# Rotary halves by transfers instead of ScalarE copies, and more idle matmuls in the prologue

**Trace summary.** The page is one execution under the profiler, slowest core; times in us unless marked ns, Lnnn a source line. Parts: engine busy times, 40 slices in busy tenths (PEclk is TensorE's granted clock), DMA queues, the critical chain, the costliest instruction groups (busy, mean ns, idle before and its releaser), DMA issues. The chain is left out here.

```text
span 209.5 us, 3514 instructions; the slowest of 8 cores (205.9 to 209.5 us)
## 1 busy us (share of the span) xinstructions
PE 193.5 (92%) x1293; PEld 125.7 (60%) x1293; DVE 149.6 (71%) x272; ACT 118.0 (56%) x208; POOL 103.1 (49%) x86
## 2 busy tenths in 40 slices
PE   7599989999999999999999999997899899987994
PEld 7467768745544546536464455575886444466993
DVE  3369946686989989979979978477967886026324
ACT  2258796897989676696466564441315376850020
POOL 7233566659476785774957654908030970001000
PEclk9958995999999999999999999999999999999999
DMA  5983265525404350510699900000000000000000
GB/s 93 249 222 73 57 150 116 136 61 120 21 0 105 75 125 6 119 31 7 147 239 305 325 38 0 0 3 0 0 3 0 3 0 0 3 0 3 0 2 13
DMA packets 8189, 14.94 MB, mean 71 GB/s; under 512 B 1931, under 2 KB 3083, under 8 KB 8012
## 3 DMA queue, kind: packets, MB, share of 16 engines
q1 hardware_dynamic: 8172, 14.72, 29.3%
HBM read 8.36 MB, written 0.07 MB: 40 GB/s over the span
## 5 line engine op out<-in xcount | busy, mean ns | idle before, releaser
L1185 ACT ACTIVATE probs<-bank 128x512 f32<-128x512 f32 x64 | 38.1, 599 | 21.8 <-PE bank L547 20.9
L906 DVE TENSOR_REDUCE mneg<-bank 128x1 fp32r<-128x512 f32 x64 | 42.2, 673 | 10.9 <-PE bank L518 10.7
L1300 POOL TENSOR_TENSOR psums<-psums,probs 128x512 f32<-128x512 f32 x32 | 43.4, 1358 | 11.5 <-ACT probs L1185 10.1
L546 PE MATMUL bank<-qaux,khaux 97*128 97x512 f32 x64 | 29.9, 467 | 2.0 <-ACT probs L1185 1.2
L554 PE MATMUL bank<-probs,vst 128*64 128x512 f32 x128 | 30.8, 604 | 0.0
L608 PE MATMUL bank<-onesb 128*128 128x128 bf16 x360 | 26.3, 233 | 1.2 <-DVE onesb L816 1.1
L1300 POOL TENSOR_TENSOR psums<-probs 128x512 f32<-128x512 f32 x16 | 20.4, 1276 | 13.2 <-ACT probs L1185 13.2
L518 PE MATMUL bank<-khaux,qaux 96*128 96x512 f32 x64 | 26.5, 422 | 0.4 <-DVE mneg L906 0.3
L547 PE MATMUL bank<-qfull,klohi 128*128 128x512 f32 x64 | 26.0, 406 | 0.0
L608 PEld LDWEIGHTS bank<-onesb 128*128 128x128 bf16 x360 | 23.6, 106 | 3.2 <-DVE onesb L816 1.1
L546 PEld LDWEIGHTS bank<-qaux,khaux 97*128 97x128 f32 x64 | 12.5, 195 | 20.4 <-issue 14.9
(11 more groups left out here) (194 smaller groups left out, 327.8 us busy)
## 6 DMA issues: line engine op xcount, KB each, us to landing
qfull<-qhi SPq DMA_DIRECT2D x16, 128.0 KB, 2.4
qfull<-qlo SPq DMA_DIRECT2D x16, 128.0 KB, 2.4
warena<-in_w SPq DMA_DIRECT2D x2, 1024.0 KB, 9.6
w2s<-in_w SPq DMA_DIRECT2D x1, 2048.0 KB, 17.2
qaux<-qhi SPq DMA_DIRECT2D x15, 128.0 KB, 2.3
cossin<-in_cos_sin SPq DMA_DIRECT2D x1, 512.0 KB, 7.3
warena<-in_rest_w SPq DMA_DIRECT2D x1, 512.0 KB, 9.1
prepw<-in_prep_w SPq DMA_DIRECT2D x1, 512.0 KB, 10.6
```

The source lines that it names most:

```text
L546: nc.tensor.matmul(STB[t % 2][:], khaux[0:MROW + 1, g, keys], qaux[0:MROW + 1, u], start=True, stop=False)
L906: nc.vector.tensor_reduce(mneg[:, n % 2, t:t + 1], MAXB[t % 2][:], AX.X, ALU.max, negate=True).then_inc(a_mx, 1)
L1185: nc.scalar.activation(probs[:, n % 4, t], STB[t % 2][:], ACT.Exp, scale=HD ** -0.5).then_inc(a_exp, 1)
L1300: ins = nc.gpsimd.tensor_tensor(sums, probs[:, n % 4, 0] if t == 1 else sums, probs[:, n % 4, t], ALU.add)
```

**Old kernel.**

| | us |
|---|---|
| median of 3 runs | 210.51 (210.47 to 210.6) |
| profiled execution | 211.35 |
| its span, slowest core | 209.5 |
| TensorE busy | 193.5 (92%) |
| VectorE busy | 149.6 (71%) |
| ScalarE busy | 118.0 (56%) |
| GpSimd busy | 103.1 (49%) |

**Reference program.**

```python
def _rotate_half(x):
    x1, x2 = (x[..., :x.shape[-1] // 2], x[..., x.shape[-1] // 2:])
    return jnp.concatenate([-x2, x1], axis=-1)
q = (x @ Wq).reshape(b, l, H, HD).transpose(0, 2, 1, 3)
k = (x @ Wk).reshape(b, l, KV, HD).transpose(0, 2, 1, 3)
v = (x @ Wv).reshape(b, l, KV, HD).transpose(0, 2, 1, 3)
q = q * cos + _rotate_half(q) * sin
k = k * cos + _rotate_half(k) * sin
attn = jnp.einsum('bhqd,bhkd->bhqk', q, k) / math.sqrt(HD) + alibi
out = jnp.einsum('bhqk,bhkd->bhqd', jax.nn.softmax(attn, axis=-1), v)
x = x + out.reshape(b, l, H * HD) @ Wo
# then x + cross-attention(layernorm(x)) and x + block(layernorm(x)) with 16 small heads and 8 experts
```

**Modification.** For jobs 4 to 9, ScalarE makes one copy of the whole bank into the job's `qk` buffer ("raw"), and four transfers on SyncE's queue move its blocks of 32 rows into their turned places in `rope_s`. The multiplication by sin and what follows it stand one place later in the plan. On TensorE, 18 and 16 idle matmuls are added ahead of the first transposes, behind the events of the first layer norm, 30 ahead of the projection of job 2, and 26 instead of 14 follow that of job 3.

```diff
@@ -53,6 +53,7 @@
 JOBS = [("q", 0, 0), ("k", 0), ("q", 0, 1), ("q", 1, 0), ("q", 1, 1), ("k", 1), ("q", 2, 0), ("q", 2, 1), ("q", 3, 0), ("q", 3, 1)]
 EARLY = (1, 3)
 TURNED = 2
+BY_DMA = 4
 BLOCKS = len(JOBS) + TURNED
 
 
@@ -100,16 +101,15 @@
     put(1, 1, ("lo", 3))
     put(1, 3, ("prep", 1))
     for i, v in zip(range(4, len(JOBS)), (1, 2, 4, 5, 7, 9)):
-        put(v, 1, ("proj", i, 0), ("swap", i, 0))
-        put(v, 2, ("swap", i, 1))
+        put(v, 1, ("proj", i, 0), ("raw", i))
         put(v, 3, ("cos", i))
-        put(v + 1, 0, ("sin", i))
-        put(v + 1, 1, ("add", i))
-        put(v + 1, 2, ("hi", i))
-        put(v + 1, 3, ("lo", i))
+        put(v + 1, 1, ("sin", i))
+        put(v + 1, 2, ("add", i))
+        put(v + 1, 3, ("hi", i))
+        put(v + 2, 0, ("lo", i))
         if JOBS[i][0] == "k":
-            put(v + 2, 0, ("hi1", i))
-            put(v + 2, 1, ("lo1", i))
+            put(v + 2, 1, ("hi1", i))
+            put(v + 2, 2, ("lo1", i))
 
     for p in range(PAIRS - 2):
         v = 2 * p + 2
@@ -308,9 +308,10 @@
         a_misc = [sem(f"a_misc{n}") for n in range(2)]
         a_mfree = [sem(f"a_mfree{n}") for n in range(2)]
         a_first, a_swap, a_cos, a_sin, a_psin, a_qdirect = (sem(f"a_{n}") for n in ("first", "swap", "cos", "sin", "psin", "qdirect"))
-        a_qk, a_hi, a_khigh = sem("a_qk"), sem("a_hi"), sem("a_khigh")
+        a_qk, a_hi, a_khigh, a_raw = sem("a_qk"), sem("a_hi"), sem("a_khigh"), sem("a_raw")
+        a_turned = [sem(f"a_turned{i}") for i in range(2)]
         a_lo = [sem(f"a_lo{i}") for i in range(len(JOBS))]
-        a_qh, a_q = ([sem(f"{name}{i}") for i in range(len(JOBS))] for name in ("a_qh", "a_q"))
+        a_qh, a_q = ([sem(f"{name}{i}") if JOBS[i][0] == "q" else None for i in range(len(JOBS))] for name in ("a_qh", "a_q"))
         a_qaux = [sem(f"a_qaux{s}") for s in range(2)]
         a_sq, a_mx, a_m, a_mrow = sem("a_sq"), sem("a_mx"), sem("a_m"), sem("a_mrow")
         a_st, a_exp, a_psum = sem("a_st"), sem("a_exp"), sem("a_psum")
@@ -407,21 +408,35 @@
                     half, u = slice(HD * j, HD * j + HD), G * (g % 2) + 2 * p + j
                     sp.dma_start(qfull[HD:P, u].bitcast(F32), qlo[half, i % 2].bitcast(F32)).then_inc(a_q[i], 16)
 
+            def turn_rows(i):
+                sp.wait_ge(a_raw, i - BY_DMA + 1)
+                sp.wait_ge(a_qk, i - 1)
+                for n in range(4):
+                    dst, src = slice(32 * n, 32 * n + 32), slice(32 * (n ^ 1), 32 * (n ^ 1) + 32)
+                    sp.dma_start(rope_s[dst, i % 2], qk[src, i % 2]).then_inc(a_turned[i % 2], 16)
+
             position_rows(0)
             position_rows(1)
             score_operands(0)
             score_operands(job_of(0, 1))
             score_operands(job_of(1, 0))
             sp.dma_start(wos[:], wo_att).then_inc(s_wo, 16)
+            turn_rows(job_of(1, 1))
+            turn_rows(JOBS.index(("k", 1)))
             score_operands(job_of(1, 1))
             for dst, src in ((lncols, ln_cols), (wproj, w_proj), (splitc, split_cols), (gatew, gate_w), (wmv, w_mv)):
                 sp.dma_start(dst[:], src).then_inc(s_later, 16)
             for dst, src in ((box, bo_x), (gateb, gate_b), (eid, expert_id), (mask8, mask)):
                 sp.dma_start(dst[:], src.partition_broadcast(P)).then_inc(s_later, 16)
-            for g in range(2, KV):
-                position_rows(g)
-                for p in range(2):
-                    score_operands(job_of(g, p))
+            position_rows(2)
+            turn_rows(job_of(2, 0))
+            turn_rows(job_of(2, 1))
+            score_operands(job_of(2, 0))
+            score_operands(job_of(2, 1))
+            position_rows(3)
+            for p in range(2):
+                turn_rows(job_of(3, p))
+                score_operands(job_of(3, p))
             sp.wait_ge(a_whi, 2)
             sp.wait_ge(a_wlo, 2)
             for c in range(2):
@@ -481,6 +496,8 @@
                     prep(e[1], take(e)).then_inc(a_misc[turn(e)[0]], 1)
                 elif kind == "proj":
                     i, turned = e[1:]
+                    if i == TURNED:
+                        keep_warm(30, ROWB)
                     pe.wait_ge(a_wlo, 1 if weight_block(i, turned) < 2 * TURNED else 2)
                     if (i, turned) == (0, 0):
                         pe.wait_ge(s_xhi, 1)
@@ -493,7 +510,7 @@
                         ins = nc.tensor.matmul(mb[:], w[:, cols], xT[:], start=(w is wlo), stop=(xT is xlo))
                     ins.then_inc(done, 1)
                     if i == 3:
-                        keep_warm(14, ROWB)
+                        keep_warm(26, ROWB)
                 elif kind == "v":
                     pe.wait_ge(s_wv, 16)
                     pe.wait_ge(s_xnT, 1)
@@ -608,6 +625,10 @@
                     nc.tensor.matmul(idle[:, 0:P], onesb[:], onesb[:], start=True, stop=True)
 
             keep_warm(49, MISC[1])
+            pe.wait_ge(s_stat, 1)
+            keep_warm(18, MISC[1])
+            pe.wait_ge(s_rstd, 1)
+            keep_warm(16, MISC[1])
             pe.wait_ge(s_w[0], 16)
             for t in range(QT):
                 pe.wait_ge(s_nrm, t + 1)
@@ -864,8 +885,11 @@
                         nc.vector.tensor_tensor(rope_c[:, i % 2], early_bank(i, 0)[:], cosT, ALU.mult).then_inc(a_cos, 1)
                         return
                     mb = arrived(("proj", i, 0))
+                    if i >= BY_DMA:
+                        dve.wait_ge(a_raw, i - BY_DMA + 1)
+                    elif i >= TURNED:
+                        dve.wait_ge(a_swap, i - TURNED + 1)
                     if i >= TURNED:
-                        dve.wait_ge(a_swap, i - TURNED + 1)
                         dve.wait_ge(a_qk, i - 1)
                     nc.vector.tensor_tensor(rope_c[:, i % 2], mb[:], cosT, ALU.mult).then_inc(a_mfree[turn(("proj", i, 0))[0]], 1)
                 elif kind == "sin" and e[1] != 2:
@@ -879,6 +903,8 @@
                     else:
                         if i in EARLY:
                             dve.wait_ge(a_swap, i - TURNED + 1)
+                        else:
+                            dve.wait_ge(a_turned[i % 2], 64 * ((i - BY_DMA) // 2 + 1))
                         nc.vector.tensor_tensor(rope_s[:, i % 2], rope_s[:, i % 2], sinT, ALU.mult).then_inc(a_sin, 1)
                 elif kind == "add":
                     i = e[1]
@@ -1149,6 +1175,13 @@
                         ins = nc.scalar.copy(rope_s[dst, i % 2], mb[src, :])
                     if j == 1:
                         ins.then_inc(a_swap, 1)
+                elif kind == "raw":
+                    i = e[1]
+                    b, before = turn(("proj", i, 0))
+                    act.wait_ge(a_misc[b], before + 1)
+                    act.wait_ge(a_lo[i - 2], 2 if JOBS[i - 2][0] == "k" else 1)
+                    act.wait_ge(a_hi, i - 1)
+                    nc.scalar.copy(qk[:, i % 2], MISC[b][:]).then_inc(a_raw, 1)
                 elif kind == "hi":
                     i = e[1]
                     act.wait_ge(a_qk, i + 1)
```

More of the change, by code:

```diff
@@ L330, in decoder_kernel @@
         g_stat, g_rstd, g_nrm, g_pe, g_xT = (sem(f"g_{n}") for n in ("stat", "rstd", "nrm", "pe", "xT"))
-        g_gate, g_diag, g_mask, g_xm = (sem(f"g_{n}") for n in ("gate", "diag", "mask", "xm"))
+        g_diag, g_mask, g_xm = (sem(f"g_{n}") for n in ("diag", "mask", "xm"))
         e_w1, e_w2, e_w2hi, e_w2lo = (sem(f"e_{n}") for n in ("w1", "w2", "w2hi", "w2lo"))
```

**Outcome.** Slower: a run takes 2.6% more time than it did.

The change made the kernel slower: 216.44 us median (215.31 to 217.19) against 210.56 us in the same runs, a ratio of 1.0258 (95% interval 1.0224 to 1.0291). The profiled execution took 216.78 us with a span of 215.0 us on core 0, the slowest. Each ratio is taken over the fast executions and is not the quotient of the two medians, so where the two differ the text gives both.

A forecast was written before the change was run, and what follows sets the result against it. Bounds: TensorE's serial prologue up to about 20 us, much at lower clock; then full TensorE and VectorE in the attention loop. Sum: -2.4 (clock) - 0.5 (ScalarE) + 0.8 (stalls) + 0.7 (idle matmuls) = -1.4 us; 209.1 us, 206.8 to 211.4.

The forecast's parts named there:

- Stalls by transfers: VectorE waiting for turned rows where the queue first waits for another job: 0.8 us charged.
- the ordinary path: Copy to VectorE's operand: transfer lands in about 2.4 us, with queueing some 5 us, inside a head of about 6.7 us.
- the exception: Transfers for which the queue first waits for another job; 0.8 us charged for stalls.
- The kept clock: Prologue up to about 20 us: 34 idle matmuls fill a 2.4 us wait; if clock stays up, 2.4 us gained.
- The other idle matmuls: 12 added behind the early projection take back up to 0.7 us; 30 ahead of the third job cost 1 us if slower.
- The drop after 30 us: Second drop of TensorE's clock, after 30 us: expected to stay.
- ScalarE: 0.5 us forecast: Copies removed for six jobs: 10 us of ScalarE in all, nearly all off the path; 0.5 us gained for early heads.
- The slower outcome: Slow idle matmuls delay transposes 1.3 us, clock drops anyway, 30 more cost 1 us, transfers stall VectorE: about 212.8 us; slower 0.25.
- the slow rate: New idle matmuls ahead of the transposes at 0.110 us each, the rate of the first 49; 34 take 3.7 us.

**Why the prediction was wrong.**

**The main cause.** The kernel became 5.9 us slower because two groups of turned rows (the rotary halves, moved by transfers instead of ScalarE's copies) came late: SyncE's queue is served in order, and in it these transfers stood behind work that they don't depend on. With the rows of the job of head 7 put ahead of the position rows of the last key head, the kernel took 213.23 instead of 216.44 us. With the 512 KB load of the output weights put behind the first two jobs' rows as well, it took 211.05 us, against 210.5 us before the change. These two moves in the queue give back 5.4 of the 5.9 us (4.9 of 5.4 us by the ratios to the kernel before, 1.0258 and 1.0025); without the added idle matmuls they give 5.0 us. In the trace of the change, the rows of the job of head 7 were ready at 77.0 us and were issued from 81.4 us on; VectorE waited 3.0 us for them, TensorE 2.9 us for VectorE, and the granted clock then fell to 0.68 from 90 to 95 us. The Trainium skill, DMA: Bandwidth & Descriptors, section Anatomy of one DMA — SWDGE (gpsimd) path, says of transfers issued by GpSimd that the DMA engines don't wait on semaphores and that a wait happens on the issuing sequencer before dispatch. The trace of SyncE's queue agrees: the position rows were issued at 80.65 us, when head 7's last score was done at 80.62, and the turned rows, ready since 77.0 us, 0.1 us behind them. The load of the output weights costs in another way: about 1 us at the issue and about 1 us at the landing (3.2 to 3.9 us behind it, 2.0 us without).

**Stalls by transfers: 0.8 us forecast, about 5 us measured.** The prediction named the mechanism, a queue that first waits for another job, and sized the ordinary path well (about 5 us from copy to operand forecast; four issues of 0.6 us and a landing of 2.0 us were measured). The step that failed was to give the exception a lump sum instead of walking the queue's order: for each transfer, what stands ahead of it, when that is released, and when its reader comes. The release of the position rows (end of the scores of head 7) and the place of the sin product (in head 8) were both in the code.

**A stall also took the clock.** The prediction saw only VectorE waiting. That stopped TensorE as well, which waits for the row maxima that VectorE takes, and the clock fell behind the stalls: head 9 took 9.0 to 9.5 us on four cores and 7.4 us on the others, and head 3, behind the first stall, 10.0 us on two cores where a third with the same stall and no drop took 8.4 us.

**The kept clock: 2.4 us forecast, nothing measured.** The 34 idle matmuls ahead of the first transposes did what was forecast of them in the change's traced execution: they ran at 0.066 us each and the clock stayed at 1.00 from 10 to 20 us on all cores. (With the queue mended, three cores of the traced execution fell to 0.56 to 0.88 from 11 to 17 us all the same, behind a wait of 1.5 to 2.3 us for VectorE.) But alone they left the time where it was (210.86 us, ratio 1.0005, 0.9983 to 1.0027), and with the other idle matmuls the kernel was slower (212.33 us, 1.0066). Two things were missed. With all the idle matmuls the early projections were done 1.7 us sooner in the mean of the cores (2.4 us on core 5), but the next one waits for weights that GpSimd splits, so that it started 0.4 us sooner (0.7 on core 5) and the first score product 0.05 us (0.35). And the clock then fell in head 1 on six cores instead of four, where it costs about 2 us (8.6 against 6.6 us for that head before the change). The price of 2.4 us was read across cores, from spans and mean clocks; but the two slowest cores had the drop in head 1 as well as the early one, and 2.0 and 2.2 us of the 3.6 and 3.1 us by which they were longer lay in that head (8.6 and 8.8 us against 6.6 on the fastest), so the slope priced the later drop more than the early one.

**The other idle matmuls: 0.7 us forecast for 12, nothing in the sum for 30.** The 12 were sized well: 26 took 1.62 us where 14 had taken 0.95. But these 42 cost about 1.3 us by the runs (ratio 1.0066 with all 76, 1.0005 with the 34 alone); the first score product comes 0.4 us later with them, and the rest of their cost stays open.

**The drop after 30 us would stay.** It did, and in the traces it reached more cores; what was left out is that a clock kept up early does not prevent it.

**ScalarE: 0.5 us forecast.** About right in size. Its busy time fell by 11.5 us, and with the queue mended heads 2 to 9 take 53.4 us instead of 53.7, and head 1 takes 6.2 instead of 6.6 us on cores without a drop. The kernel as a whole was still not faster than before (ratio 1.0025, 1.0004 to 1.0046).

**The slower outcome.** It was priced at 212.8 us and reached 216.4 us: most of it had been put on idle matmuls at the slow rate, which did not come in the traced execution, and only a little on the transfers.

**Still open.** With the transfers in place, the added idle matmuls make the kernel 1.5 to 2 us faster (216.44 against 218.24 us, and 211.05 against 213.23 us with the queue mended), and alone they make it slower (ratio 1.0066). When they are left out of the kernel with the transfers, the trace shows a packet of instructions among the operands' transfers of head 8; no run separated whether it is the cause.

**What to carry to other kernels.**

When an on-engine copy becomes a transfer, walk the issuing queue in order: for each new transfer, note when its source is ready, what stands ahead of it and on which event that waits, and when the reader comes (here the order of two pairs of issues decided about 5 us). A lower clock early in a kernel is worth only what the next event that TensorE doesn't control allows, so look for that event (here GpSimd's split of the weights) before pricing the clock. When cores are compared to price a clock drop, first check at which time each core had its drops.

**What the runs showed of the hardware.**

- A clock kept up in the prologue did not save the drop in head 1 (from about 30 us): in the five traced executions with the idle matmuls in the prologue it came on 4 to 6 of the eight cores, in the three without on 3 or 4. With no other edit it was six instead of four.
- A count of idle matmuls in the prologue changed waits 45 us later: without them, with the queue mended, a packet of instructions (queue q8; ten packets of 0.16 MB in all on the profile page of the kernel before) came near 64 us among the operands' transfers on every core, and these landed in 2.9 to 3.2 instead of 2.3 us. That the packet is the cause was not tried. The Trainium skill, Runtime: NRT & Kernel Launch, section Instruction fetch mechanics, says that an engine's instructions are refilled in blocks of 16 KB by its own queue; the profile page's 0.16 MB for ten packets agrees.
